# Summing two chunks of softmax probabilities on GpSimd before TensorE totals them, in a fused graph-and-attention kernel

## The chip, the cores and the metric

One core of a Trainium2 chip. The metric is the time of one execution in microseconds (us), the median of three runs. The shares and rows below come from one further execution, recorded by the hardware profiler.

## The reference

The input is `x` (16 batch items, 512 rows, 128 features) and `adj` (16, 512, 512). Each item goes through a layernorm, a message-passing layer over `adj`, another layernorm, and then causal attention with 4 heads of 4 experts (32 wide), a gate over the experts, a residual and a small feed-forward part with two more layernorms. The part that the change touches is the softmax of the scores:

```python
scores = jnp.einsum('bnesd,bntd->bnest', q, k) * d ** 0.5 + causal
att = jax.nn.softmax(scores, axis=-1)
qkv = jnp.einsum('bnest,bntd->bnesd', att, v)
```

With p = exp(scores - maximum), the kernel computes the numerator (sum over t of p times v) and the denominator (sum over t of p) apart, and divides later.

## The kernel before

**Tiling.** For one head the probabilities lie transposed in SBUF, in `PT`: the key position t runs over the 128 partitions, in four chunks of 128 keys, and the query position s runs along the row. Chunk c is needed only for queries from 128c on, because the mask is causal, so its row for one expert is 512, 384, 256 or 128 numbers wide, all float32. `PT` has two buffers, which heads use in turn. ScalarE writes it by 11 exponentials a head (`exps`, L857): numbers 0 to 3 are the four experts of the first chunk, 4 to 7 those of the second, 8 and 9 the third, 10 the fourth.

**The two sums.** `values` (L685) multiplies each chunk by V into the PSUM bank `O`. The use named `L` (L732) multiplies the same chunks by a matrix of ones, 32 columns wide, into a shared PSUM bank `SH`: expert e takes the 32 output rows from 32e on, so the four experts of a chunk run side by side in four column strips of the array. Per head that is 16 matmuls, four for each chunk; the profile has two MATMUL records for each, since float32 takes two passes, so 32 records. ScalarE then copies the result to `Lsb` (L883), and TensorE transposes it (use `LT`).

**Order of the work.** Every engine runs its own instruction list, and lists are written out by hand on one grid: a loop pass (an item v) has four quarters k = 0 to 3, one per head, and each quarter has 16 slots. An engine works through its list strictly in that order. Heads are staggered: quarter k computes the maxima of head k (11 tiles `MX` of three PSUM banks, reduced by VectorE at L998), the scores and exponentials of the head two quarters back (exponentials 6 and 7 at slot 9), and the denominators `L` of the head three quarters back, at slot 7. Semaphores are the only tie between engines. The loop's middle (items 3 to 13) is a hardware loop; the first and last items are written out.

**What GpSimd does.** Its list holds, by quarter and slot: the power -0.5 of the layernorms (`rs` (0,0) and (1,8), `trs` (0,12) and (2,7)), the products of the tail (`g` (1,0), `fx` (1,5), `h1m` (1,15), `g2` and `fo` (2,13), `fmul` (3,12)), and the mixing of the experts (`prod`, `half`, `mixed`, for heads 0 to 2 at (3,3) to (3,5) and head 3 at (3,15)).

**VectorE instructions named below.** `tve` (L1154) ahead of `trs`; `xn` (L1016), the normalised rows, at (1,11); `zr` to `lsub` (L1116 to L1122), the gate's logits, at (2,12), which ScalarE's `lex` (L944) waits for at (2,14), in front of exponential 10; `nzT` (L1069) at (3,10); `fgs` (L1209) at (3,12); `outb` (L1217) at (3,15); `Om` (L1234) at slot 0, which `nat0` on TensorE (L721) waits for.

Of the kernel before, what the change touches and what calls it, by code (L numbers as in the profile page):

```python
# [19 lines left out]
ALU = mybir.AluOpType  # L20
# [7 lines left out]
B, S, H = 16, 512, 128  # L28
NH, NE = 4, 4
D = H // NH  # L30
P = 128
C = S // P
# [22 lines left out]
PT_OFF = [0, 2048, 3584, 4608]  # L55
PT_W = 5120
LAST_CHUNK = [3, 7, 9, 10]

AV_SLOT = [6, 11, 16, 16]


USES = [
# [82 lines left out]
def use_count(ph, v, name, k):  # L145

    bank = BANK[name, k]
    base = 0
    for q in PHASES:
        mine = [u for u in q.uses if BANK[u] == bank]  # L150
        if q is ph:
            at = base + mine.index((name, k))
            return bank, (at if isinstance(v, int) else (v - ph.v0) * len(mine) + at)
        base += q.count * len(mine)
# [78 lines left out]
def head(v, k, lag):  # L233

    return (v, k - lag) if k >= lag else (v - 1, k - lag + 4)
# [21 lines left out]
def build(nc, x, adj, w_mu, w_p, w_d, w_r, out):  # L257
    ctx = ExitStack()
    with ctx:
        def sb(name, shape, dt=F32):  # L260
            return ctx.enter_context(nc.sbuf_tensor(name, shape, dt))

        def sem(name):
            return ctx.enter_context(nc.semaphore(name))
# [7 lines left out]
        ones = sb("ones", [P, D])  # L272
# [53 lines left out]
        PT = sb("PT", [P, 2, PT_W])  # L326
        mrep = sb("mrep", [P, NH, S], BF16)
        Om = sb("Om", [P, S])
        Lsb = sb("Lsb", [P, S])
        nat = sb("nat", [P, NH, C, NATW])  # L330
        rL = sb("rL", [P, NH, C, NE])

# [54 lines left out]
        sh_full = [sem(f"shared_full{i}") for i in range(2)]  # L387
# [2 lines left out]
        mx_free = sem("max_scores_reduced")  # L390
        st_full = sem("scores_full")
        exp_done = sem("exp_done")
        o_done = sem("outputs_done")
        mhi_done = sem("max_high")
        v_copied = sem("v_copied")
# [123 lines left out]
        def mix_head(eng, b, n):  # L519
# [14 lines left out]
            if n == 0:  # L534
                wait(eng, mix_kept, b * 16)
            eng.tensor_tensor(mixed[:, :, n, :], half[:, n % 2, :, 0, :], half[:, n % 2, :, 1, :],
                              ALU.add).then_inc(x_pool.sem, 1)

        def product(eng, ph, v, t, b, step):

            def row(name):
                return wr_s[:, WR[name]].unsqueeze(1).to_broadcast([P, G16, D])

            if step in ("g", "g2"):
                eng.wait_ge(w_in, 16 * N_W)
                eng.wait_ge(t.dve.sem, t.dve.after(b, "xs" if step == "g" else "xs2"))
                eng.tensor_tensor(t.g, t.xs, row("ln_g" if step == "g" else "fn_g"), ALU.mult).then_inc(t.pool.sem, 1)
            elif step == "fx":
                eng.wait_ge(t.pool.sem, t.pool.after(b, "g"))
                eng.tensor_tensor(t.fx, t.g, row("ln_b"), ALU.add).then_inc(t.pool.sem, 1)  # L550
            elif step == "fo":
                eng.wait_ge(t.pool.sem, t.pool.after(b, "g2"))
                eng.tensor_tensor(t.fo, t.g, row("fn_b"), ALU.add).then_inc(t.pool.sem, 1)
            elif step == "h1m":
                bank, c = use_count(ph, v, t.use("h1T"), 1)
                eng.wait_ge(sh_free[bank], c + 1)
                eng.wait_ge(t.dve.sem, t.dve.after(b, "nzf"))
                eng.tensor_tensor(t.h1m, t.h1r, t.nzf, ALU.mult).then_inc(t.pool.sem, 1)
            elif step == "fmul":
                eng.wait_ge(t.dve.sem, t.dve.after(b, "fgs"))  # L560
                gate = t.fgs.rearrange("p c n -> p (c n)").unsqueeze(2).to_broadcast([P, G16, D])
                eng.tensor_tensor(t.mul, t.fo, gate, ALU.mult).then_inc(t.pool.sem, 1)

        @block.gpsimd
        def _(pool):

            pool.memset(mhalf[:], -0.5)
            for t in (ident, identb, maskneg):
                pool.memset(t[:], 0.0)
            pool.memset(masknegT[:], 0.0)  # L570
            pool.memset(blocks[:], 1.0)
            pool.memset(nat_w[:, :, 0:P], 0.0)
            pool.memset(fgT_s[:], 0.0)
            pool.memset(ones[:], 1.0)
            pool.memset(hS[:, :, H:H + 1], 1.0)
            pool.memset(hS[:, :, H + 1:132], 0.0).then_inc(c_done, 1)
            pool.wait_ge(c_done, 1)
            for t in (ident, identb):
                pool.affine_select(out=t[:], in_=t[:], compare_op=ALU.not_equal, fill=1.0, base=0, pattern=[[-1, P]],
                                   channel_multiplier=1)  # L580
            for n in range(NH):
                pool.affine_select(out=nat_w[:, n, 0:P], in_=nat_w[:, n, 0:P], compare_op=ALU.not_equal, fill=1.0, base=0,
                                   pattern=[[-1, P]], channel_multiplier=1)
            pool.affine_select(out=masknegT[:], in_=masknegT[:], compare_op=ALU.is_ge, fill=BIG, base=0,
                               pattern=[[0, NE], [1, P]], channel_multiplier=-1)

            pool.affine_select(out=blocks[:], in_=blocks[:], compare_op=ALU.is_ge, fill=0.0, base=0,
                               pattern=[[-D, NH]], channel_multiplier=1)
            pool.affine_select(out=maskneg[:], in_=maskneg[:], compare_op=ALU.is_ge, fill=BIG, base=0,
                               pattern=[[0, NE], [-1, P]], channel_multiplier=1).then_inc(c_done, 1)  # L590
            pool.wait_ge(c_done, 2)

            pool.affine_select(out=blocks[:], in_=blocks[:], compare_op=ALU.is_ge, fill=0.0, base=D - 1,
                               pattern=[[D, NH]], channel_multiplier=-1).then_inc(c_done, 1)

            def power(steps, dst, src):
                pool.tensor_tensor(dst, src, mhalf[:, 0:src.shape[-1]], ALU.pow).then_inc(steps.sem, 1)  # L597

            def body(ph, v):
                for k in range(4):  # L600
                    for s in range(SLOTS):
                        at = (k, s)
                        if ph.prep and at == POOL_AT["rs"]:
                            pool.wait_ge(g_dve.sem, g_dve.after(v + 1, "var"))
                            power(g_pool, rs[:], ve[:])
                        if ph.prep and at == POOL_AT["rs2"]:
                            pool.wait_ge(g_dve.sem, g_dve.after(v + 1, "var2"))
                            power(g_pool, rs[:], ve[:])
                        for n in range(NH):
                            if ph.prev and at == POOL_AT[f"mix{n}"] and not ph.ending:  # L610
                                mix_head(pool, v - 1, n)
                        for t, b in tails(ph, v, tail_a, tail_b):
                            tail(ph, v, t, b, at)

            def tail(ph, v, t, b, at):
                if at == POOL_AT["trs"]:
                    pool.wait_ge(t.dve.sem, t.dve.after(b, "ve"))
                    power(t.pool, t.rs, t.ve)
                if at == POOL_AT["trs2"]:
                    pool.wait_ge(t.dve.sem, t.dve.after(b, "ve2"))  # L620
                    power(t.pool, t.rs, t.ve)
                for step in ("g", "fx", "h1m", "g2", "fo", "fmul"):
                    if at == POOL_AT[step] and not ph.ending:
                        product(pool, ph, v, t, b, step)

            run(pool, body)

        @block.tensor
        def _(pe):
# [4 lines left out]
            def body(ph, v):  # L634
# [66 lines left out]
                def shared_use(name, k):  # L701
                    if name == "mT":
                        b, n = head(v, k, 1)
                        pe.wait_ge(mx_free, (b * 4 + n + 1) * TILES)
                        dst, full = shared(name, k)
                        top = mx[:, n % 2].rearrange("p e c -> p (e c)")
                        nc.tensor.transpose(dst[0:J, 0:P], top, ident[:]).then_inc(full, 1)
                    elif name == "q":
                        n = (k + LOOK) % NH
                        if k == 2:  # L710
                            done("sxT", 2)
                        dst, full = shared(name, k)
                        nc.tensor.matmul(dst, wq_s[:, n, :], sxT[:], start=True, stop=True).then_inc(full, 1)  # L713
                    elif name in ("nat0", "nat1"):
                        b, n = head(v, k, 3)
                        if name == "nat0":
                            pe.wait_ge(om_done, b * 4 + n + 1)
                        dst, full = shared(name, k)
                        for i in range(2):
                            c = 2 * int(name[3]) + i  # L720
                            mm = nc.tensor.matmul(dst[:, i * NATW:i * NATW + NATW], Om[:, c * P:c * P + P], nat_w[:, n, :],  # L721
                                                  start=True, stop=True)
                        mm.then_inc(full, 1)
                    elif name == "L":

                        b, n = head(v, k, 3)
                        dst, full = shared(name, k)
                        for t in range(C):
                            w = S - P * t
                            for e in range(NE):  # L730
                                a = PT_OFF[t] + e * w
                                mm = nc.tensor.matmul(dst[D * e:D * e + D, P * t:S], ones[:], PT[:, n % 2, a:a + w],  # L732
                                                      start=(t == 0), stop=(t == C - 1))
                        mm.then_inc(full, 1)
                    elif name == "LT":
                        b, n = head(v, k, 3)
# [547 lines left out]
```

## Time and profile before

| | before |
|---|---|
| median of 3 runs | 1264.25 us (1264.14 to 1264.85) |
| the profiled execution: own time | 1265.07 us |
| its span (first to last instruction) | 1263.0 us |
| TensorE matmul busy | 1155.1 us, 91% |
| VectorE busy | 914.7 us, 72% |
| ScalarE busy | 635.7 us, 50% |
| GpSimd busy | 364.2 us, 29% |
| TensorE clock granted, mean | 0.963 |

A line of the profile names the kernel's line, the engine (PE is TensorE, PEld its weight loads, DVE VectorE, ACT ScalarE, POOL GpSimd), the operation, what it writes and reads, and the shapes. A share of the span is an average; whether an engine holds the others up has to be read from what it waits for in the loop.

### The profile page before, as it was taken

Reading aid. Unit: us, or ns where it says so; the run is one execution under the profiler, and the core shown is the slowest. Engines: PE = TensorE matmul, PEld = TensorE weight load, DVE = VectorE, ACT = ScalarE, POOL = GpSimd, SP = SyncE. Lnnn points to the kernel's source line nnn. Section 1 sums busy time; section 2 is a strip of 40 time slices with the busy share of each in tenths; the row PEclk is TensorE's granted clock in tenths of the full one; section 3 lists DMA queues with packets and bytes.
Section 4 is the critical chain, followed back from the end, with each engine's and each line's share of the span. In section 5 each row is a group of like instructions: output and inputs, shape, how many; then the busy total and the mean of one; then the engine's idle time right before and its main releaser. Section 6 shows DMA issues by size and latency. Waiting matters only on the chain.

```text
span 1263.0 us, 30275 instructions
## 1 busy us (share of the span) xinstructions
PE 1155.1 (91%) x9584; PEld 647.3 (51%) x9584; DVE 914.7 (72%) x2173; ACT 635.7 (50%) x1330; POOL 364.2 (29%) x347
## 2 busy tenths in 40 slices
PE   3789999999999999999999999999999999998822
PEld 2436455555655555554655455565555555554412
DVE  3566766777778777777877878777877777776476
ACT  1245564655555554545555554555556464554411
POOL 2000020324233232424243242423323242424121
PEclk8689999999999999999999999999999999999956
DMA  3342323232413323231423323242332322130000
GB/s 107 96 123 74 104 79 95 79 109 78 117 51 91 97 82 94 78 114 45 127 68 85 100 70 106 73 118 54 88 100 81 95 79 74 46 103 10 18 17 17
DMA packets 81893, 102.36 MB, mean 81 GB/s; under 512 B 11700, under 2 KB 61364, under 8 KB 81844
## 3 DMA queue, kind: packets, MB, share of 16 engines
q1 hardware_dynamic: 81844, 101.72, 28.4%
q8 instruction: 29, 0.48, 0.2%
q14 instruction: 20, 0.16, 0.0%
HBM read 63.41 MB, written 23.07 MB: 68 GB/s over the span
## 4 chain that ended last, share of the span: by engine, by line
PE 72%; DVE 14%; issue 5%; ACT 2%; DVEq 1%; POOL 1%; POOLq 0%; ACTq 0%
PE SH L732 12%; PE O L685 10%; PE MX L655 9%; PE ST L670 8%; PE SH L721 6%; PE SH L692 4%; PE SH L760 4%; PE MX L659 3%; PE ST L673 3%; PE SH L713 3%; PE SH L749 2%; DVE mx L998 2%; DVE outb L1217 1%; PE SH L814 1%; PE SH L803 1%
## 5 line engine op out<-in xcount | busy, mean ns | idle before, releaser
L998 DVE TENSOR_REDUCE mx<-MX 128x1 f32<-128x384 f32 (+3 forms) x704 | 435.1, 637 | 152.0 <-PE MX L659 140.2
L857 ACT ACTIVATE PT<-ST 128x512 f32<-128x512 f32 (+1 forms) x704 | 361.2, 557 | 134.4 <-PE ST L673 133.6
L655 PE MATMUL MX<-KT,QT 96*128 96x512 f16 (+3 forms) x1024 | 255.8, 303 | 5.7 <-DVE mx L998 5.2
L670 PE MATMUL ST<-QT,KT 98*128 98x512 f16 (+1 forms) x704 | 236.1, 363 | 3.3 <-ACT PT L857 1.8
L685 PE MATMUL O<-PT,V 128*32 128x512 f32 (+3 forms) x2048 | 181.0, 442 | 6.6 <-ACT PT L857 6.3
L659 PE MATMUL MX<-maskneg,identb 128*128 128x128 bf16 (+2 forms) x704 | 172.8, 245 | 0.0
L673 PE MATMUL ST<-masknegT,identb 128*128 128x128 bf16 (+2 forms) x704 | 172.0, 244 | 0.0
L597 POOL TENSOR_TENSOR trs<-tve,mhalf 128x16 f32<-128x16 f32 x30 | 87.1, 2902 | 290.9 <-DVE tve L1154 290.9
L655 PEld LDWEIGHTS MX<-KT,QT 96*128 96x128 f16 x1024 | 91.6, 98 | 145.2 <-issue 67.3
L732 PE MATMUL SH<-PT,ones 128*32 128x512 f32 (+3 forms) x2048 | 152.7, 439 | 6.2 <-DVE mlo L1077 5.3
L732 PEld LDWEIGHTS SH<-PT,ones 128*32 128x32 f32 x2048 | 60.4, 110 | 95.1 <-issue 73.6
L597 POOL TENSOR_TENSOR rs<-ve,mhalf 128x4 f32<-128x4 f32 x32 | 32.5, 1017 | 260.7 <-DVE ve L1011 260.7
L670 PEld LDWEIGHTS ST<-QT,KT 98*128 98x128 f16 x704 | 69.5, 99 | 70.9 <-ACT PT L857 23.9
L721 PE MATMUL SH<-nat_w,Om 128*128 128x144 f32 x512 | 92.5, 303 | 12.5 <-DVE mlo L1077 11.7
L721 PEld LDWEIGHTS SH<-nat_w,Om 128*128 128x128 f32 x512 | 70.0, 190 | 56.3 <-DVE mlo L1077 17.7
L883 ACT COPY Lsb<-SH 128x512 f32<-128x512 f32 x64 | 37.5, 586 | 119.3 <-PE SH L732 119.3
L889 ACT COPY nat<-SH 128x288 f32<-128x288 f32 x128 | 51.1, 400 | 87.0 <-PE SH L721 55.0
L528 POOL TENSOR_TENSOR prod<-nat,lw 128x512 f32<-128x512 f32 x60 | 62.9, 1049 | 69.7 <-DVE lw L1130 69.7
L685 PEld LDWEIGHTS O<-PT,V 128*32 128x32 f32 x2048 | 45.2, 108 | 73.6 <-ACT PT L857 31.1
L673 PEld LDWEIGHTS ST<-masknegT,identb 128*128 128x128 bf16 x704 | 69.6, 99 | 17.8 <-issue 9.9
L659 PEld LDWEIGHTS MX<-maskneg,identb 128*128 128x128 bf16 x704 | 69.2, 98 | 10.9 <-issue 0.9
L713 PE MATMUL SH<-sxT,wq_s 128*128 128x512 f32 x128 | 71.6, 642 | 2.3 <-DVE klo L1087 1.5
(174 smaller groups left out, 1484.8 us busy)
## 6 DMA issues: line engine op xcount, KB each, us to landing
QT<-q_scratch SPq DMA_DIRECT2D x128, 256.0 KB, 3.8
adj_i<-adj SPq DMA_DIRECT2D x16, 1024.0 KB, 6.5
q_scratch<-qhi SPq DMA_DIRECT2D x64, 128.0 KB
q_scratch<-qlo SPq DMA_DIRECT2D x64, 128.0 KB
mrep<-nonzero_scratch SPq DMA_DIRECT2D x64, 128.0 KB
xin<-x SPq DMA_DIRECT2D x16, 256.0 KB, 2.9
x2ring<-x SPq DMA_DIRECT2D x16, 256.0 KB, 2.5
KT<-khi SPq DMA_DIRECT2D x128, 32.0 KB, 3.1
```

Of the source, the lines that this page charges most:

```text
L528: eng.tensor_tensor(prod[:, n % 2], nat[:, n, :, 0:P].rearrange("p c (e d) -> p c e d", d=D), w, ALU.mult).then_inc(x_pool.sem, 1)
L597: pool.tensor_tensor(dst, src, mhalf[:, 0:src.shape[-1]], ALU.pow).then_inc(steps.sem, 1)
L655: nc.tensor.matmul(MX[:, mx_bank(n, pos), i * w:i * w + w], QT[0:96, n, e0 + i, P * c:P * c + P], KT[0:96, n, 0:w], start=(i == 0), stop=F ...
L659: nc.tensor.matmul(diag, identb[:], maskneg[:, 0:ne, :], start=False, stop=True).then_inc(mx_full, 1)
L670: nc.tensor.matmul(bank, KT[:, n, P * t:P * t + P], QT[0:98, n, e0:e0 + ne, P * t:S], start=True, stop=False)
L673: nc.tensor.matmul(bank[:, :, 0:P], identb[:], masknegT[:, 0:ne, :], start=False, stop=True).then_inc(st_full, 1)
L685: mm = nc.tensor.matmul(O[D * e:D * e + D, P * t:S], V[:, n, t, :], PT[:, n % 2, a:a + w], start=(t == 0), stop=(t == C - 1))
L713: nc.tensor.matmul(dst, wq_s[:, n, :], sxT[:], start=True, stop=True).then_inc(full, 1)
L721: mm = nc.tensor.matmul(dst[:, i * NATW:i * NATW + NATW], Om[:, c * P:c * P + P], nat_w[:, n, :], start=True, stop=True)
L732: mm = nc.tensor.matmul(dst[D * e:D * e + D, P * t:S], ones[:], PT[:, n % 2, a:a + w], start=(t == 0), stop=(t == C - 1))
L857: nc.scalar.activation(PT[:, n % 2, a:a + ne * w], ST[:, (11 * n + c) % 2, 0:ne * w], ACT.Exp, scale=SCALE).then_inc(exp_done, 1)
L998: nc.vector.tensor_reduce(mx[:, n % 2, e0:e0 + ne, c], tile, AX.X, ALU.max).then_inc(mx_free, 1)
```

## The change

GpSimd gets two additions a head at slot 10 (`add_chunk`): for experts 0 and 1, and then 2 and 3, it adds the second chunk's probabilities to the part of the first chunk that covers the same queries (from 128 on), 384 numbers an expert, into a new tile `psum`. It waits for exponential 7 of the head, and for the `L` of the head before to be finished, since that reads `psum`. `L` on TensorE then sums the first chunk's first 128 queries, waits for the additions, and sums `psum` (384 wide) and the third and fourth chunks. `values` is unchanged and still reads `PT`.

```diff
--- before.py
+++ after.py
@@ -57,6 +57,9 @@
 LAST_CHUNK = [3, 7, 9, 10]
 
 AV_SLOT = [6, 11, 16, 16]
+
+
+ADD_SLOT, ADD_PARTS = 10, 2
 
 
 USES = [
@@ -327,6 +330,7 @@
         mrep = sb("mrep", [P, NH, S], BF16)
         Om = sb("Om", [P, S])
         Lsb = sb("Lsb", [P, S])
+        psum = sb("psum", [P, NE, S - P])
         nat = sb("nat", [P, NH, C, NATW])
         rL = sb("rL", [P, NH, C, NE])
 
@@ -390,6 +394,7 @@
         mx_free = sem("max_scores_reduced")
         st_full = sem("scores_full")
         exp_done = sem("exp_done")
+        added = sem("probabilities_added")
         o_done = sem("outputs_done")
         mhi_done = sem("max_high")
         v_copied = sem("v_copied")
@@ -536,6 +541,22 @@
             eng.tensor_tensor(mixed[:, :, n, :], half[:, n % 2, :, 0, :], half[:, n % 2, :, 1, :],
                               ALU.add).then_inc(x_pool.sem, 1)
 
+        def add_chunk(pool, ph, v, k, b, n):
+
+            i = b * 4 + n
+            w = S - P
+            ne = NE // ADD_PARTS
+            pool.wait_ge(exp_done, i * 11 + LAST_CHUNK[1] + 1)
+            if ph.has("L", k):
+                bank, c = use_count(ph, v, "L", k)
+                pool.wait_ge(sh_full[bank], c + 1)
+            for part in range(ADD_PARTS):
+                e0 = part * ne
+                first = PT[:, n % 2, e0 * S:e0 * S + ne * S].rearrange("p (e s) -> p e s", e=ne)[:, :, P:S]
+                a = PT_OFF[1] + e0 * w
+                second = PT[:, n % 2, a:a + ne * w].rearrange("p (e s) -> p e s", e=ne)
+                pool.tensor_tensor(psum[:, e0:e0 + ne], first, second, ALU.add).then_inc(added, 1)
+
         def product(eng, ph, v, t, b, step):
 
             def row(name):
@@ -600,6 +621,8 @@
                 for k in range(4):
                     for s in range(SLOTS):
                         at = (k, s)
+                        if s == ADD_SLOT and ph.block(k, 2):
+                            add_chunk(pool, ph, v, k, *head(v, k, 2))
                         if ph.prep and at == POOL_AT["rs"]:
                             pool.wait_ge(g_dve.sem, g_dve.after(v + 1, "var"))
                             power(g_pool, rs[:], ve[:])
@@ -725,12 +748,18 @@
 
                         b, n = head(v, k, 3)
                         dst, full = shared(name, k)
-                        for t in range(C):
+                        for e in range(NE):
+                            nc.tensor.matmul(dst[D * e:D * e + D, 0:P], ones[:], PT[:, n % 2, e * S:e * S + P],
+                                             start=True, stop=True)
+                        pe.wait_ge(added, (b * 4 + n + 1) * ADD_PARTS)
+                        for e in range(NE):
+                            nc.tensor.matmul(dst[D * e:D * e + D, P:S], ones[:], psum[:, e, :], start=True, stop=False)
+                        for t in range(2, C):
                             w = S - P * t
                             for e in range(NE):
                                 a = PT_OFF[t] + e * w
                                 mm = nc.tensor.matmul(dst[D * e:D * e + D, P * t:S], ones[:], PT[:, n % 2, a:a + w],
-                                                      start=(t == 0), stop=(t == C - 1))
+                                                      start=False, stop=(t == C - 1))
                         mm.then_inc(full, 1)
                     elif name == "LT":
                         b, n = head(v, k, 3)
```

## Rows read from the trace of the kernel before

**Rows 1.** The page's busy table (engine, busy us, share, instructions) and granted clock.
```profile
PE 1155.1 (91%) x9584; PEld 647.3 (51%) x9584; DVE 914.7 (72%) x2173; ACT 635.7 (50%) x1330; POOL 364.2 (29%) x347
...
PEclk8689999999999999999999999999999999999956
```

**Rows 2.** Busy time by windows, one pass of the loop: length, then each engine.
```profile
599.93:672.16 72.23, 70.40 (x598) 39.61 (x598) 55.57 (x135) 39.52 (x83) 24.38 (x22) 1.00 0.30 88
```

**Rows 3.** Waits of TensorE in that pass: total us, times, longest.
```profile
PE SH L721 <- DVE mlo L1077: 0.9, 1, 0.9
PE O L685 <- ACT PT L857: 0.4, 1, 0.4
PE SH L732 <- DVE mlo L1077: 0.3, 1, 0.3
```

**Rows 4.** TensorE's timeline over one `L`, from windows cut at its parts (start, us).
```profile
605.15 2.36 PE L732 MATMUL SH<-PT,ones 128*32 128x512 f32 x32
...
606.04 0.81 PE L732 MATMUL SH<-PT,ones 128*32 128x384 f32 x6
...
606.68 0.61 PE L732 MATMUL SH<-PT,ones 128*32 128x256 f32 x8
...
607.45 0.34 PE L655 MATMUL MX<-KT,QT 96*128 96x384 f16 x1
```

**Rows 5.** Groups by line and shape on GpSimd: busy us, mean ns.
```profile
L528 POOL TENSOR_TENSOR prod<-nat,lw 128x512 f32<-128x512 f32 x60 | 62.9, 1049 | 69.7 <-DVE lw L1130 69.7
L531 POOL TENSOR_TENSOR half<-prod 128x256 f32<-128x256 f32 x60 | 48.1, 802 | 4.7
...
L558 POOL TENSOR_TENSOR h1m<-h1r,nzf 128x512 f32<-128x512 f32 x13 | 16.6, 1281 | 74.8 <-ACT h1r L916 74.8
```

**Rows 6.** Timeline, VectorE beside GpSimd at `nzT` and at `outb`.
```profile
41.76 0.42 DVE L1069 TENSOR_SCALAR nzT<-sxT 128x512 bf16<-128x512 f32 x1
...
163.72 1.05 POOL L528 TENSOR_TENSOR prod<-nat,lw 128x512 f32<-128x512 f32 x1
163.90 1.16 DVE L1069 TENSOR_SCALAR nzT<-sxT 128x512 bf16<-128x512 f32 x1
...
659.38 0.68 DVE L998 TENSOR_REDUCE mx<-MX 128x2 f32<-128x512 f32 x1
659.74 0.73 POOL L531 TENSOR_TENSOR half<-prod 128x256 f32<-128x256 f32 x1
...
668.70 1.05 POOL L528 TENSOR_TENSOR prod<-nat,lw 128x512 f32<-128x512 f32 x1
669.04 1.26 DVE L1217 TENSOR_TENSOR outb<-x2ring,fmul 128x512 f32<-128x512 f32 x1
669.83 1.05 POOL L531 TENSOR_TENSOR half<-prod 128x256 f32<-128x256 f32 x1
```

**Rows 7.** Timeline, third quarter of the pass (k = 2), all engines.
```profile
645.88 0.87 ACT L857 ACTIVATE PT<-ST 128x384 f32<-128x384 f32 x2 [0.37 <-PE ST L673]
...
649.65 0.59 DVE L1116 TENSOR_TENSOR zr<-nat,rL 128x256 f32<-128x256 f32 x1
...
651.50 0.26 ACT L944 ACTIVATE lex<-lsub 128x64 f32<-128x64 f32 x1 [1.05 <-DVE lsub L1122]
651.66 1.07 ACT L857 ACTIVATE PT<-ST 128x512 f32<-128x512 f32 x2
...
652.29 0.42 PE L685 MATMUL O<-PT,V 128*32 128x128 f32 x8 [0.38 <-ACT PT L857]
```

**Rows 8.** Timeline of the other three quarters, in order of time.
```profile
611.57 0.17 DVE L1154 TENSOR_SCALAR tve<-tvs 128x16 f32<-128x16 f32 x1
...
627.76 0.88 ACT L857 ACTIVATE PT<-ST 128x384 f32<-128x384 f32 x2
...
629.28 1.04 DVE L1016 TENSOR_SCALAR xn<-x,mv,rs 128x128 f32<-128x128 f32 x4
...
641.76 2.36 PE L732 MATMUL SH<-PT,ones 128*32 128x512 f32 x32 [0.30 <-DVE mlo L1077]
...
662.89 0.45 POOL L536 TENSOR_TENSOR mixed<-half 128x128 f32<-128x128 f32 x1
...
667.69 1.05 POOL L562 TENSOR_TENSOR fmul<-fo,fgs 128x512 f32<-128x512 f32 x1 [4.34 <-DVE fgs L1209]
```

## The prediction

> **What bounds the kernel.** I read the page's busy table and clock first, then the windows of one loop pass with TensorE's waits in it, and then timelines. TensorE is busy 91% of the span, and from the fourth slice to the last but two its granted clock is full [rows 1]. The share hides the ends; one pass of the loop is plainer: 72.23 us, in which TensorE is busy 70.40 and VectorE 55.57, GpSimd 24.38 [rows 2]. TensorE's named waits in the pass are 0.9, 0.4 and 0.3 us [rows 3]. So the order on TensorE sets the pass, and what is taken from its list comes off the time, unless another engine becomes late for one of those waits. The two larger ones are where lateness already goes straight into TensorE: `nat0` at the start of a pass, behind `Om` on VectorE, and `values` at the start of the last quarter, behind an exponential. A microsecond of lateness there costs a microsecond.
>
> **What the change removes.** One `L` takes 32 records from 605.15 to 607.45, where the next matmul starts [rows 4]. The chunk of 384 starts at 606.04 and the chunk of 256 at 606.68: 0.64 us for the four experts, side by side, both passes. After the change the list has one group of 128, one of 384, one of 256 and one of 128, where it had 512, 384, 256 and 128. The 512 is cut into 128 and 384 columns, and the old 384 is gone. If time goes with columns, 0.64 us of 2.30 disappear. It does: 512 takes 0.89 us (605.15 to 606.04) and 384 takes 0.64 (606.04 to 606.68), 1.7 ns a column in both. With 64 heads this is 64 x 0.64 = 41.0 us, at full clock.
>
> The new wait in the middle of `L` is the first thing that could eat it. It can't be late: in the second quarter exponential 7 ends at 627.76 + 0.88 = 628.64, the additions would end near 632.4 (below), and the next `L` starts at 641.76 [rows 8], over 9 us later. A wait that is met still stands in front of a weight load, behind a group of only 128 columns. No row shows that; below it is nothing, above it is the 0.3 us that the `L` at 641.76 waited for another engine, x 64 = 19 us. I take 0, since in the row of 605.15 the `L` starts behind satisfied waits without any idle mark.
>
> **What the additions cost GpSimd.** Each adds 128x768 float32. With two dense inputs 512 took 1281 ns (`h1m`); 256 took about 0.73 us when nothing was beside it (`half` at 659.74) [rows 5, 6]. That is 0.55 us for 256 more numbers, 2.15 ns each, so 768 take 1.28 + 256 x 2.15 ns = 1.83 us. Bounds: at `prod`'s rate (1049 ns for 512) it is 1.6; at the rate of the `half` that was in VectorE's way (1.05 us for 256, rows 6) it is 3.1. I take 1.83, the nearest kind. A pair is 3.65 us, 64 pairs 234 us. GpSimd goes from 364 to about 600 busy, far from full, so throughput isn't the question. The question is who is beside it and behind it.
>
> **Who is beside it.** `nzT` takes 0.42 us alone, but 1.16 when it started 0.18 us into a `prod`; it ended at 165.06, 0.29 after that `prod` (164.77). `outb`, with two inputs in SBUF, started inside a `prod` too and ended 0.55 us after it, and the `half` behind took 1.05 in place of 0.73. A reduction from PSUM inside a `half` took its usual 0.68 [rows 6]. So certain VectorE instructions stand until GpSimd's running instruction is over, and the products on GpSimd have been short so far, 1.3 us or less [rows 5]. Instructions of 1.83 us, two in a row in each quarter, are a new thing beside them. The Trainium skill's page SBUF — State Buffer, section Who interferes with whom, states this as an exclusive lock on a shared port pair, held for the whole instruction, against VectorE instructions with two SBUF inputs and those in a two-port mode, `tensor_scalar` among them. Here rows 6 agree. By that rule `xn` below is held as well, which would put the second quarter's term at 0.6 to 1.3 us rather than 0.3, and the time at 1247 to 1257.
>
> Placing a pair behind exponential 7 of each quarter, with the rows as they stand (the pass shrinks in front of it, and what follows moves with it):
>
> First quarter: the pair is running when `tve` comes at 611.57 [rows 8], and holds it about 1 us. The reductions behind it are late by as much, but three `MX` banks stand between them and TensorE, and `trs` still ends ahead of its use. Price 0 to 0.3, I take 0.1.
>
> Second quarter: the pair runs 628.7 to 632.4, and `xn` (four instructions, SBUF to SBUF) comes at 629.28 [rows 8]. Whether it is held like `nzT` no row shows. If not, 0. If it is and all four pass behind the first half, VectorE is 1.2 us late, and `h1m` behind the second half may be late by 0.6. If the second half gets in between them, VectorE is 3.3 us late, of which the `MX` banks cover some 2, and 1.3 reach TensorE. I take 0.3.
>
> Third quarter: exponential 7 ends at 645.88 + 0.87 = 646.75, the pair at about 650.45. `zr`, two inputs in SBUF, comes at 649.65 [rows 7], so it is held 0.8 us. Behind it hang `lsub`, then `lex` on ScalarE, which already sat idle 1.05 us for it, then the exponential at 651.66, for which TensorE already waits 0.38. The chain has no slack left. Price 0 (if the pair is at `prod`'s rate and over at 650.0, nearly) to 1.0; I take 0.8.
>
> Last quarter: GpSimd is at the mixing until 662.89 + 0.45 = 663.34 [rows 8], now up to 0.8 later, and the pair ends near 667.8, where `fmul` was issued at 667.69 after 4.34 us idle. So the addition fills a gap nearly exactly, `fgs` may be held by its end, and `outb`, `Om` and `nat0` hang behind `fmul`. Price 0 to 1, I take 0.2.
>
> Together 0.1 + 0.3 + 0.8 + 0.2 = 1.4 us a pass. `zr` and the tail need earlier items, so about 14 passes count: 20 us. TensorE's net gain is 41 - 20 = 21 us. The profiled execution took 1265.07, so it would become 1244; its span is 2 us shorter than that, and the runs' median 0.8 lower. From the median: 1264.25 - 21 = 1243.
>
> **Rivals.**
>
> *All of it arrives.* The held instructions fall where their engine has idle time. For: VectorE is idle 16.7 us in a pass [rows 2]. Against: the third quarter's chain has none. 1264.25 - 41 = 1223 us.
>
> *More is given back.* `xn` is split by the second half (1.3 rather than 0.3), the last quarter costs 0.8: 0.1 + 1.3 + 0.8 + 0.8 = 3.0 at the worst, 2.3 in its middle, x 14 = 32, so 1255. The Trainium skill's rule above gives the holding of `xn` and so speaks for this one; who comes first after the first half, it leaves to the order of issue.
>
> *Slower than before.* One mechanism: GpSimd's halves take longer than 1.83 us. In the third quarter `zr` then starts as much later as the pair ends later, one for one into TensorE, and in the last quarter `fmul` does too. With the pair 0.6 us longer (a half of 2.1 us) the pass loses 0.1 + 0.4 + 1.4 + 0.8 = 2.7 against 2.56 gained (4 x 0.64), and that is the point of decision. At 2.5 us a half it is some 0.2 + 1.0 + 2.1 + 1.2 = 4.5, so 14 x 4.5 - 41 = 22 us slower, 1286; near 2.2, 1270. For it: the `half` of 1.05 us. Against: nothing but `zr` and a few small instructions would be in the additions' way.
>
> *The narrow groups don't get cheaper.* If a group had a least time, the split 512 would give nothing back. Four loads and 128 columns would have to take more than their 0.22 us; the group of 256 with that of 128 and the way to the next matmul took 606.68 to 607.45, 0.77 for 384 columns against 0.64 for one group of 384, so at most 0.13 us a head is at stake, 8 us: 1251.
>
> **How the numbers follow.** Own sum with its own spread (1234 to 1250): 0.47. All of it arrives (1223 to 1233): 0.20. More given back, or the narrow groups on top (1251 to 1261): 0.17. Nothing left, within 0.2% (1261.7 to 1266.8): 0.06. Slower: 0.10. 0.2% is 2.5 us, about what a measurement of this kernel tells from no change. Faster is 0.47 + 0.20 + 0.17, less 0.01 for the edge, 0.83; same 0.07; slower 0.10. The range for 8 in 10 runs from 1223, the full gain, to 1260, and leaves out the slower and unchanged cases.
>
> **What would show it.** L732's busy time falls from 2.36 to about 1.72 us an `L`, so 152.7 to 112 in all, with no idle in front of the `psum` group. The loop pass falls from 72.23 to about 71.1 (69.7 if all arrives). GpSimd shows 128 additions of 1.8 us, busy about 600. `zr` goes from 0.59 to about 1.4 us, `tve` from 0.17 to over 1, `xn` rises if held. TensorE's wait for the exponential in front of `values` rises from 0.4 to about 1.2. Wrong would be: halves over 2.1 us; `zr` untouched, if the pair ends before it; a wait on `added`; or a pause in the middle of `L`.

## The result and the profile after

| | before | after |
|---|---|---|
| median | 1264.20 us (1263.47 to 1264.85, 4 runs) | 1254.82 us (1253.60 to 1255.56, 4 runs) |
| ratio of the times | | 0.9928, 95% interval 0.9916 to 0.9940 |
| span of the profiled execution | 1263.0 us | 1253.1 us |
| one pass of the loop | 72.23 us | 71.66 us |

The change made the kernel 9.4 us faster, 0.7%. The forecast was 21 us. The time lies inside the stated range, but the gain is less than half of the forecast one. All times here and below are medians of runs in the faster of two states; one of the ten runs of e9, 1363.91 us at a granted clock of 0.83, was in the slower one and is left out.

The busy table of the page after:

```profile
PE 1115.6 (89%) x9492; PEld 644.7 (51%) x9584; DVE 970.0 (77%) x2173; ACT 636.3 (51%) x1330; POOL 594.5 (47%) x475
```

TensorE lost 39.5 us of busy time, close to the 41.0 that were taken from its list, and its share fell too, from 91% to 89%: it waits more [rows 1]. VectorE gained 55 us of busy time though its list is the same. That is time in which its instructions stood, as the rows of the quarters show below. GpSimd has 230 us more.

The groups of the additions and of the `L` after (busy us, mean ns), and one `L` in TensorE's timeline:

```profile
L558 POOL TENSOR_TENSOR psum<-PT 128x768 f32<-128x768 f32 x128 | 229.8, 1816 | 178.6 <-ACT PT L886 172.3
...
L756 PE MATMUL SH<-psum,ones 128*32 128x384 f32 x512 | 53.0, 486 | 0.0
```
```profile
618.91 0.43 PE L752 MATMUL SH<-PT,ones 128*32 128x128 f32 x8
619.15 0.83 PE L756 MATMUL SH<-psum,ones 128*32 128x384 f32 x8
619.79 0.83 PE L761 MATMUL SH<-PT,ones 128*32 128x256 f32 x16
620.56 0.34 PE L678 MATMUL MX<-KT,QT 96*128 96x384 f16 x1
```

An addition takes 1816 ns. The `psum` group has no idle time in front of it, and an `L` runs from 618.91 to 620.56, 1.65 us, where it ran 2.30 [rows 4].

One pass after by windows, and TensorE's waits in it, which answer to [rows 2, 3]. Behind the engines the windows give the granted clock, the DMA engines' busy share and GB/s:

```profile
594.40:666.05 71.65, 68.02 (x592) 39.39 (x598) 59.26 (x134) 39.53 (x84) 38.74 (x30) 1.00 0.32 88
```
```profile
PE O L708 <- ACT PT L886: 1.0, 1, 1.0
PE SH L744 <- DVE mlo L1106: 0.9, 1, 0.9
PE MX L678 <- DVE mx L1027: 0.6, 1, 0.6
PE SH L752 <- DVE mlo L1106: 0.3, 1, 0.3
PE SH L744 <- DVE qlo L1112: 0.2, 1, 0.2
```

The wait ahead of `values` rose from 0.4 to 1.0 us. Two are new: 0.6 for a reduction of `MX`, and 0.2 for `qlo` on VectorE, which `nat0` of the third quarter waits for.

Where in the pass? The second quarter, GpSimd, VectorE and the late matmul (start, us):

```profile
622.29 3.58 POOL L558 TENSOR_TENSOR psum<-PT 128x768 f32<-128x768 f32 x2 [0.66 <-ACT PT L886]
...
622.77 3.70 DVE L1045 TENSOR_SCALAR xn<-x,mv,rs 128x128 f32<-128x128 f32 x4
...
626.39 1.28 DVE L1027 TENSOR_REDUCE mx<-MX 128x1 f32<-128x512 f32 x2
...
627.12 0.34 PE L678 MATMUL MX<-KT,QT 96*128 96x384 f16 x1 [0.62 <-DVE mx L1027]
...
627.59 0.41 DVE L1208 TENSOR_SCALAR nzf<-fxT 128x512 f32<-128x512 f32 x1
...
628.08 1.27 POOL L579 TENSOR_TENSOR h1m<-h1r,nzf 128x512 f32<-128x512 f32 x1 [2.21 <-DVE nzf L1208]
```

The four `xn` took 1.04 us before [rows 8]; they take 3.70 now and end at 626.47, 0.6 us after the pair. The first is held until the first addition is over, the other three until the second is. The reduction behind them is late, and TensorE, three `MX` banks ahead, waits for it. `nzf`, and with it `h1m` and TensorE's matmuls on `h1m`, are late as well.

The third quarter (compare [rows 7]):

```profile
643.77 1.24 DVE L1145 TENSOR_TENSOR zr<-nat,rL 128x256 f32<-128x256 f32 x1
...
646.27 0.26 ACT L973 ACTIVATE lex<-lsub 128x64 f32<-128x64 f32 x1 [1.69 <-DVE lsub L1151]
...
646.43 1.07 ACT L886 ACTIVATE PT<-ST 128x512 f32<-128x512 f32 x2
...
647.07 0.42 PE L708 MATMUL O<-PT,V 128*32 128x128 f32 x8 [1.02 <-ACT PT L886]
```

`zr` takes 1.24 instead of 0.59 us, ScalarE sits idle 1.69 instead of 1.05 for `lex`, TensorE 1.02 instead of 0.38 for the exponential: the same 0.64 handed on three times.

A ledger of the pass. The start of each TensorE instruction of a pass is set against the same instruction of the kernel before; where the difference jumps, time was lost or won. Us per pass; differences under 0.04 each are left out, so a column adds up within 0.07 of the pass.

```
place                              after    e1     e4     e5     e7
the four L                         -2.55  -2.56  -2.56  -2.56  -2.56
first quarter (msg0 behind tve)    +0.07    0    +0.08    0      0
second: MX bank behind xn          +0.79    0      0    +0.09  +0.57
second: matmuls on h1m             +0.30    0    +0.22  +0.29  +0.30
third: nat0 behind qlo             +0.19  +0.19  +0.19  +0.19  +0.19
third: exponential behind zr, lex  +0.65    0    +0.64    0    +0.18
fourth                             +0.05    0      0    +0.05  +0.22
change of the pass, measured       -0.57  -2.37  -1.44  -1.98  -1.05
```

### The profile page after: what moved, and what is told of

Its sections match the earlier page's. It is cut to its first block, busy times and chain, and to the rows that moved or that the text cites. A ratio compares the mean times of both kernels' runs of the same rounds, so it can differ in the third digit from the quotient of the medians.

```text
span 1253.1 us, 30462 instructions
## 1 busy us (share of the span) xinstructions
PE 1115.6 (89%) x9492; PEld 644.7 (51%) x9584; DVE 970.0 (77%) x2173; ACT 636.3 (51%) x1330; POOL 594.5 (47%) x475
## 4 chain that ended last, share of the span: by engine, by line
PE 63%; DVE 20%; issue 8%; ACT 2%; DVEq 1%; POOL 1%; POOLq 0%; ACTq 0%
PE O L708 10%; PE MX L678 9%; PE ST L693 8%; PE SH L744 6%; PE SH L715 4%; PE SH L789 4%; PE MX L682 3%; PE SH L761 3%; PE SH L756 3%; PE SH L736 3%; DVE mx L1027 2%; PE ST L696 2%; DVE xn L1045 2%; PE SH L778 2%; DVE zr L1145 2%
## 5 line engine op out<-in xcount | busy, mean ns | idle before, releaser
L558 POOL TENSOR_TENSOR psum<-PT 128x768 f32<-128x768 f32 x128 | 229.8, 1816 | 178.6 <-ACT PT L886 172.3
L682 PE MATMUL MX<-maskneg,identb 128*128 128x128 bf16 (+2 forms) x676 | 162.1, 240 | 0.0
L696 PE MATMUL ST<-masknegT,identb 128*128 128x128 bf16 (+1 forms) x640 | 147.8, 231 | 0.0
L1112 DVE TENSOR_TENSOR qlo<-SH,qhi 128x512 f16<-128x512 f32 x64 | 44.0, 687 | 34.7 <-ACT qhi L906 34.7
```

Source lines behind the costliest of these rows:

```text
L558: pool.tensor_tensor(psum[:, e0:e0 + ne], first, second, ALU.add).then_inc(added, 1)
L682: nc.tensor.matmul(diag, identb[:], maskneg[:, 0:ne, :], start=False, stop=True).then_inc(mx_full, 1)
L696: nc.tensor.matmul(bank[:, :, 0:P], identb[:], masknegT[:, 0:ne, :], start=False, stop=True).then_inc(st_full, 1)
```

## The experiments

All are edits of the kernel after. Times are medians with those of before from the same chip beside them.

**e1, TensorE's part alone.** It leaves out the additions and the wait for them.

```diff
+            pool.memset(psum[:], 1.0)
...
-                        if s == ADD_SLOT and ph.block(k, 2):
-                            add_chunk(pool, ph, v, k, *head(v, k, 2))
...
-                        pe.wait_ge(added, (b * 4 + n + 1) * ADD_PARTS)
```

> The two additions and the wait for them are left out, and L sums a tile that was set to ones once, so the denominators are not those of the reference. TensorE's list is that of the change. If the four L of a pass give 2.56 us and the rest of the loss is GpSimd's, the pass of the loop is 69.7 us and the time 1264 - 41 = 1223 us. If part of the loss is TensorE's own (narrow groups, VectorE not keeping up with a faster TensorE), the pass is between 69.9 and 71.6 us and the time between 1226 and 1254.

1225.70 us against 1264.06, ratio 0.9700 (0.9684 to 0.9717). One pass, and the waits in it that are not as in [rows 3]:

```profile
572.10:641.96 69.86, 67.87 (x600) 39.44 (x600) 55.52 (x135) 39.55 (x83) 24.44 (x23) 1.00 0.32 91
```
```profile
PE SH L743 <- DVE qlo L1110: 0.2, 1, 0.2
```

So narrower groups are worth 2.37 us a pass, 38.4 us in all. Of the 2.56 in the list, 0.19 are lost without any addition: in the third quarter a shorter `L` brings TensorE to `nat0` before VectorE has done `qlo`.

**e3, powers in place of the additions.** Two instructions of the same length that hardly read SBUF. `psum` holds ones, as in e1; each power also waits for the one before it, which an addition doesn't.

```diff
-                pool.tensor_tensor(psum[:, e0:e0 + ne], first, second, ALU.add).then_inc(added, 1)
+                wait(pool, added, i * ADD_PARTS + part)
+                pool.tensor_tensor(pw[:], ones[:, 0:9], mhalf[:, 0:9], ALU.pow).then_inc(added, 1)
```

> Each addition is replaced by a power of 9 numbers, which by the rows of rs (4 numbers, 1.02 us) and trs (16 numbers, 2.90 us) takes 1.8 us as the addition does, with the same waits ahead of it and TensorE's wait behind it; psum is set to ones once, so the denominators are not those of the reference. GpSimd is as busy and its queue as late as with the change, but it hardly reads SBUF. If VectorE is held by the additions' reads, the pass falls to 69.7 to 69.9 us and the time to 1223 to 1227. If it is GpSimd's queue that is late (h1m and fmul behind the pair), the pass stays near 71.6 and the time near 1254. xn in the second quarter shows 1.04 us for its four instructions under the first theory, 3.7 only if something other than reads holds it.

1229.93 us, ratio 0.9729 (0.9713 to 0.9745). The group of the powers, one pass, and the second quarter:

```profile
L560 POOL TENSOR_TENSOR pw<-ones,mhalf 128x9 f32<-128x9 f32 x128 | 230.0, 1797 | 182.8 <-ACT PT L889 172.6 <-PE SH L718 5.2
```
```profile
574.35:644.21 69.86, 67.87 (x600) 39.43 (x600) 55.50 (x135) 39.49 (x83) 38.72 (x31) 1.00 0.33 91
```
```profile
610.92 1.79 POOL L560 TENSOR_TENSOR pw<-ones,mhalf 128x9 f32<-128x9 f32 x1 [0.75 <-ACT PT L889]
...
611.32 1.04 DVE L1048 TENSOR_SCALAR xn<-x,mv,rs 128x128 f32<-128x128 f32 x4
```

GpSimd is as busy as after (38.7 us a pass), and the pass is e1's to a hundredth. VectorE is back at 55.5 us; `xn` runs through beside a power in the 1.04 us of before. In the loop the length of GpSimd's queue costs nothing. All of the 1.80 us between 71.66 and 69.86 is due to what an addition does that a power of 9 numbers doesn't. The likely difference is how much it reads and writes in SBUF. The two also differ in the operation, and in that the powers wait for each other; no run separates these.

**e2, the additions alone.** `L` as in the kernel before, plus the wait.

```diff
...
-                        for e in range(NE):
-                            nc.tensor.matmul(dst[D * e:D * e + D, P:S], ones[:], psum[:, e, :], start=True, stop=False)
-                        for t in range(2, C):
+                        for t in range(C):
...
-                                                      start=False, stop=(t == C - 1))
+                                                      start=(t == 0), stop=(t == C - 1))
```

> GpSimd adds as in the change and TensorE waits for it, but L sums the four chunks of PT as before, 16 matmuls of 512, 384, 256 and 128 columns. If the gain of L and the loss by the additions simply add up, the pass is 72.23 + 2.0 = 74.2 us and the time 1264 + 31 = 1295 us. If most of the loss is only there because TensorE is faster, the pass is under 73.2 and the time under 1280.

1293.88 us against 1264.06, ratio 1.0234 (1.0217 to 1.0251), 2.3% slower. One pass:

```profile
531.05:605.16 74.11, 70.86 (x600) 39.60 (x599) 59.37 (x135) 39.51 (x83) 38.84 (x31) 1.00 0.31 85
```

Loss and gain nearly add up: +1.87 for the additions and -2.37 for `L` make -0.50, against -0.57 for both.

**e4, the second addition behind `xn`.**

```diff
             for part in range(ADD_PARTS):
                 e0 = part * ne
+                if part == 1 and k == 1 and ph.prep:
+                    pool.wait_ge(g_dve.sem, g_dve.after(v + 1, "xn2"))
```

> Only one thing differs from the change: in the second quarter GpSimd's second addition also waits until xn is normalised, so it can't get in between the four instructions of xn. If the splitting of xn is what stalls TensorE there (0.8 us on an MX bank), xn is over within 2.5 us of its start in place of 3.7, that wait of TensorE goes, and the pass falls from 71.65 to 70.9 us, the time by 0.75 x 14 = 10 to 1244. But the second addition then ends later and nzf and h1m with it: if that costs what the splitting did, the pass stays within 0.2 us of 71.65 and the time near 1254.

1241.60 us, ratio 0.9827 (0.9811 to 0.9844). The second quarter:

```profile
614.13 1.81 POOL L560 TENSOR_TENSOR psum<-PT 128x768 f32<-128x768 f32 x1 [0.67 <-ACT PT L888]
...
614.61 2.19 DVE L1047 TENSOR_SCALAR xn<-x,mv,rs 128x128 f32<-128x128 f32 x4
...
616.88 1.80 POOL L560 TENSOR_TENSOR psum<-PT 128x768 f32<-128x768 f32 x1 [0.94 <-DVE xn L1047]
...
617.92 1.05 DVE L1210 TENSOR_SCALAR nzf<-fxT 128x512 f32<-128x512 f32 x1
...
619.05 1.27 POOL L581 TENSOR_TENSOR h1m<-h1r,nzf 128x512 f32<-128x512 f32 x1 [0.36 <-DVE nzf L1210]
```

`xn` waits for one addition and is over in 2.19 us, TensorE's wait for an `MX` bank is gone, and the pass is 70.80 us. That the whole second addition now comes later holds `nzf` (0.41 to 1.05 us), but costs `h1m` no more than before. This shows that the splitting of `xn` was 0.8 us a pass. The time is 2 us better than the 1244 expected, while the pass is as expected (70.9).

**e5, each addition behind its own exponentials.**

```diff
-            pool.wait_ge(exp_done, i * 11 + LAST_CHUNK[1] + 1)
...
+                pool.wait_ge(exp_done, i * 11 + 6 + 2 * part)
```

> Each addition waits only for the exponentials of its own two experts (5, then 7) instead of both for 7. In the third quarter the pair then starts right behind trs, about 0.9 us earlier, and is over before zr comes; in the first it is over before tve. If zr, held, is the 0.65 us of that quarter, zr is back at 0.59 us, TensorE's wait for the exponential ahead of values falls from 1.0 to 0.4, and as xn is still split but 0.6 us sooner over, the pass falls from 71.65 to 70.1 to 70.6 us, the time to 1232 to 1239. If the loss were a matter of how long GpSimd is busy, the pass stays at 71.65 and the time near 1254.

1237.10 us against 1263.26, ratio 0.9791 (0.9774 to 0.9807), pass 70.25 us. `zr` and `xn`:

```profile
615.96 3.00 DVE L1045 TENSOR_SCALAR xn<-x,mv,rs 128x128 f32<-128x128 f32 x4
...
636.26 0.59 DVE L1145 TENSOR_TENSOR zr<-nat,rL 128x256 f32<-128x256 f32 x1
```

The pair is over before `zr`, which costs nothing any more. `xn` is still split, but over 0.7 us sooner, and the `MX` banks cover most of that.

**e6, both.** The edits of e4 and e5.

> Both together: each addition waits for its own exponentials, and in the second quarter the second one also for xn. By the theory of the held VectorE instructions almost nothing of the 1.80 us that the additions cost a pass is left: xn held at most 0.7 us, nzf and zr not, pass 69.9 to 70.1 us against 69.86 for TensorE's part alone, time 1228 to 1231, faster than both kernels. If the additions cost by something else than who is held when, 1240 or more.

1228.85 us, ratio 0.9723 (0.9707 to 0.9740), faster than both kernels. One pass:

```profile
570.62:640.48 69.86, 67.53 (x594) 39.44 (x600) 56.49 (x134) 39.53 (x83) 39.18 (x31) 1.00 0.32 91
```

The additions are all there, and the pass is that of e1 without them.

**e7, four additions of half the length.**

```diff
-ADD_SLOT, ADD_PARTS = 10, 2
+ADD_SLOT, ADD_PARTS = 10, 4
```

> Four additions of 384 numbers in place of two of 768 (about 1.0 us each), all else as in the change. If GpSimd takes the turn between any two of xn's four instructions, xn is over about as late as with two (3.5 to 4.0 us), while zr, the pair's last quarter in its way, is held for less than the 0.65 of before: zr starts when the last but one or last is over, 0 to 0.9 us late. The pass stays within 0.4 us of 71.65, the time 1249 to 1259. If the length of one instruction alone sets the loss, it halves, and the time is 1241 to 1245.

1249.62 us, ratio 0.9895 (0.9877 to 0.9912), pass 71.18 us. The second quarter:

```profile
620.39 3.88 POOL L558 TENSOR_TENSOR psum<-PT 128x384 f32<-128x384 f32 x4 [0.66 <-ACT PT L886]
...
620.87 3.48 DVE L1045 TENSOR_SCALAR xn<-x,mv,rs 128x128 f32<-128x128 f32 x4
```

Shorter instructions help little: `xn` gives its turn to GpSimd between each two of its four and is still late by nearly the whole train. The third quarter, third and fourth addition:

```profile
640.84 2.23 POOL L558 TENSOR_TENSOR psum<-PT 128x384 f32<-128x384 f32 x2
...
641.66 0.59 DVE L1145 TENSOR_TENSOR zr<-nat,rL 128x256 f32<-128x256 f32 x1
...
642.74 0.41 DVE L1147 TENSOR_TENSOR lgb<-lg,wr_s 128x64 f32<-128x64 f32 x1
```

Here the shorter ones do help (0.18 instead of 0.65 us), and in a way that the expectation didn't have: `zr` comes 0.18 us before the third addition's recorded end and isn't held at all. It is the fourth addition that takes longer beside it (1.28 us, the others 1.00), and behind it the small `lgb` is held, 0.41 us where it took 0.23 before. In the last quarter `fgs` is held now (0.46 instead of 0.17), which is the 0.22 of the ledger.

**e8, the last pair behind `fmul`.** e3 has e1's pass but is 4.2 us longer. Its longest wait of TensorE for `mlo` (at `nat0`, after item 15) is 2.8 us, against 1.4 in e1. The wait, and the windows of the clock around it (length, engines, granted clock):

```profile
PE SH L747 <- DVE mlo L1109: 13.3, 13, 2.8
```
```profile
1128.00:1134.30 6.30, 3.48 (x34) 1.92 (x33) 5.00 (x9) 2.79 (x7) 5.57 (x5) 1.00 0.01 3
1134.30:1137.70 3.40, 3.40 (x16) 1.64 (x20) 0.73 (x2) 2.12 (x5) 0.00 (x0) 0.50 0.48 157
```

TensorE had been busy 3.48 of 6.30 us, and then ran at the lower of its two levels, 1.2 GHz, for 3.4 us. e6 has the same wait at 1.8 us, and 6.8 us at the lower level behind it:

```profile
PE SH L746 <- DVE mlo L1108: 12.4, 13, 1.8
```
```profile
1129.90:1136.70 6.80, 5.83 (x24) 3.35 (x28) 2.98 (x6) 2.85 (x6) 1.67 (x2) 0.51 0.24 78
```

The edit, on top of e6, moves one pair out of 64:

```diff
+                        last = k == 3 and ph.att and not ph.prep
-                        if s == ADD_SLOT and ph.block(k, 2):
+                        if s == ADD_SLOT and ph.block(k, 2) and not last:
...
+                        if s == SLOTS - 1 and last:
+                            add_chunk(pool, ph, v, k, *head(v, k, 2))
```

> As e6, and in the last quarter of the last item (15) the pair comes behind fmul and the mixing of head 3 instead of ahead of fmul. Powers in place of the additions gave TensorE's part alone the same pass (69.86 us) but a time 4.2 us longer, and the one wait of TensorE that was longer is that on Om after item 15 (2.8 us against 1.4), where its clock then fell to half. If GpSimd's queue ahead of fmul is that cost, the wait is back at about 1.4 us, the half-clock stretch there is gone, and the time is 1225 to 1227 against e6's 1229. If those 4 us have to do with anything else, the time stays within 1 us of e6's.

1225.34 us against 1263.52 (5 and 15 runs), ratio 0.9703 (0.9690 to 0.9717): 3.5 us less than e6, and no longer than e1. The wait, and the same window:

```profile
PE SH L749 <- DVE mlo L1111: 11.9, 13, 1.4
```
```profile
1129.90:1136.70 6.80, 5.96 (x66) 2.75 (x64) 4.00 (x5) 4.02 (x10) 5.13 (x4) 1.00 0.25 78
```

The wait is at 1.4 us as in e1, and the clock stays full there; TensorE now waits 0.6 us for the moved pair instead. So the late queue ahead of `fmul`, one of the rivals' mechanisms, does exist, at this one place where the pass is short because no next item is prepared. But it isn't all of the 3.5 us. In the profiled executions, from the start of one `zr` to the next, the last two such stretches take (us):

| | before | after | e1 | e3 | e6 | e8 |
|---|---|---|---|---|---|---|
| last but one | 66.54 | 62.88 | 63.83 | 62.32 | 63.83 | 62.32 |
| last | 52.69 | 55.32 | 50.77 | 53.82 | 54.85 | 52.76 |

The moved pair lies in the last one, and gives 2.1 us there. Another 1.5 us comes from the stretch ahead of it, which the edit doesn't reach: there e1 and e6 run 3.4 us at the lower clock, e3 and e8 don't. Why is open. So that e8 is as fast as e1 is partly luck; its last stretch is still 2.0 us longer. In the same way e3's distance from e1 is made of 3.0 us more in the last stretch, 1.5 less ahead of it, 2.2 more before the first `zr` and 0.7 more at the end.

**e9, the additions of e6 without the shorter `L`.** e6, with `L` as in e2.

> The additions placed as in e6, and L summing the four chunks of PT as before. If their cost is only which VectorE instructions they hold, additions placed out of the way are nearly free by themselves: pass 72.2 to 72.4 us, time 1264 to 1269, against 74.1 and 1294 for the additions alone where the change put them. If it costs TensorE something that GpSimd reads PT at all, the time is 1275 or more.

1264.76 us against 1263.52, ratio 1.001 (1.000 to 1.002). One pass:

```profile
517.29:589.59 72.30, 70.39 (x600) 39.64 (x600) 55.79 (x134) 39.52 (x83) 38.86 (x31) 1.00 0.31 87
```

Adding on GpSimd costs TensorE next to nothing by itself, 0.07 us a pass. In e2 the same additions, about 1 us later in three of the quarters and with one wait fewer, cost 30 us.

## Why the prediction missed

**What bounds the kernel, and what the change removes: right.** TensorE's order sets the pass. An `L` became 0.65 us shorter, 0.64 forecast, nothing was lost to narrow groups or to the wait in their middle, and an addition takes 1.82 us (1.83). `added` is never waited for in the loop. Of the 41.0 us, 38.4 arrive (e1). The missing 0.19 us a pass is a term that the sum lacked: that VectorE's `qlo` would not be ready for a TensorE that comes earlier.

**The kind of loss: right.** VectorE's instructions are held by GpSimd's additions and not by its queue (e3). That semaphores are the only tie between the engines, as the account of the kernel has it, is not so: no semaphore ties `xn` to the additions, and it waits for them all the same. First quarter 0.1 forecast, 0.07 found; third 0.8, found 0.65; last 0.2, found 0.05.

**The step that failed: the second quarter, "I take 0.3".** It measured 0.79 + 0.30 = 1.09 us. The bounds were right, 0 to 1.3 for `xn` and up to 0.6 for `h1m`, and so was the description of the bad case, "VectorE is 3.3 us late" (2.66 found). But the 0.3 is neither worked out nor one of the three cases that the prediction lists (nothing, four instructions behind the first half, the split). `nzT` in [rows 6] is a `tensor_scalar` from SBUF to SBUF that is held, and `xn` is the same kind. That left only the question who comes next after the first addition, and GpSimd's second one stands right behind it with no wait of its own. e4 and e5 show both halves of this: with the turn forbidden, `xn` needs 2.19 us; with the turn allowed and the pair earlier, 3.00. The Trainium skill, on its page SBUF — State Buffer, section Who interferes with whom, names `tensor_scalar` among the instructions that can take both ports and says that issue order decides who blocks; the traces agree, with `xn` held in both of these runs while an addition runs beside it. The lock "held for the whole instruction", which the prediction takes from that section, doesn't fit e3: beside a power of 1.80 us `xn` took its usual 1.04, and here the measurement decides.

Together the loop loses 2.0 us a pass where 1.4 were forecast. Over 14 passes that is 8 of the 12 us by which the forecast was off. The remaining 3 to 4 us lie outside the loop, for which the sum had no term: the last two stretches from `zr` to `zr` take 118.2 us after and 114.6 in e1. Part of that is the queue ahead of `fmul` after item 15, worth 2.1 us in e8. That the prediction called the clock full up to the last two slices hides such places; the kernel before, too, runs 3.4 us at the lower clock near 1140 us.

The rival "more is given back" had the right mechanism. That its 1255 us is also the measured time is partly luck: it had too much on the last quarter of each pass (0.8, found 0.05) and nothing on the end. In the rival "slower than before" the point of decision is set too low: a loss of 2.7 us over 14 passes is 38 us, and 41 are gained over all 64 heads. Nothing else hangs on it.

**What else was ruled out.** The additions made slower by VectorE: their mean is 1816 ns. The narrow groups: e1. Left open is how much of the 0.30 us at `h1m` is `nzf` and how much GpSimd's own place in the order, what the passes outside the loop lose one by one, and why the clock falls in the last but one stretch in some runs and not in others.

## What to carry to other kernels

When work moves to GpSimd, don't ask first how busy it gets but which VectorE instructions with two SBUF inputs, or `tensor_scalar` from SBUF to SBUF, start while it runs, and what is waiting for them; here a train of four short ones (`xn`, 2.66 us late) was worse off than one longer one (`zr`, 0.65), since GpSimd takes a turn between them. Start such work as early as its own data allow, and bar it with a wait at the one place where it would split a train: here a few lines of waits were worth 26 us, and one pair moved some 2 more. Where one of several cases decides a term, forecast the case that the nearest row supports and not a number between them.

## What the runs showed of the hardware

- A GpSimd power of 9 numbers, 1.80 us long, held none of `xn`, `nzf`, `zr` or `tve`; an addition of the same length held them all (`nzf` in e4, the others after). The length of the GpSimd instruction alone doesn't decide it.
- A held instruction ends shortly after the addition: `zr` started 0.96 us into the second addition and took 1.24 us, 0.39 of it after the addition's recorded end, against 0.59 alone. Whether it is released a little before that end, or had partly run, the rows don't say.
- It goes the other way too: in e7 `zr` came as an addition ended and took its 0.59 us, and the next addition took 1.28 us in place of 1.00.
- VectorE reductions from PSUM, and `klo` with one input in PSUM (0.69 us before and after), ran unhindered beside the additions.
- Two additions took 3.58 us with `xn` between them and 3.58 in the last quarter without it; four of half the length 3.88 and 3.87. The turns that `xn` gets cost GpSimd next to nothing.
